# Causal attention stage on one Trainium2 core: LayerNorm and projections batch by batch, first stacks loaded between the two batches, three split buffers, and norms whose passes interleave

**Profiler page.** How to read it: one execution, slowest core, us unless ns; L and a number is a source line. 1 busy time by engine, 2 the same in 40 slices (tenths; PEclk the granted TensorE clock), 3 DMA queues, 4 the chain that set the end, 5 groups by cost and what they waited for, 6 DMA issues and landing times.

```text
span 5064.5 us, 170723 instructions
## 1 busy us (share of the span) xinstructions
PE 4870.0 (96%) x74512; PEld 3003.8 (59%) x74512; DVE 3852.2 (76%) x4912; ACT 3542.0 (70%) x5437; POOL 2698.4 (53%) x1417
## 2 busy tenths in 40 slices
PE   8899999999999999999999999995899999989999
PEld 5577777777777777777777777773222222244444
DVE  5888888888888888888888888863877777723333
ACT  1588888888888888888888887772466666644333
POOL 1877777777777777777777777753111111110000
PEclk8899999999999999999999999997799999989999
DMA  2011111111111111111111111113111121011111
GB/s 77 22 44 44 35 32 38 51 32 35 32 50 39 36 31 45 44 36 31 41 47 36 31 36 47 32 38 76 43 40 33 39 42 36 2 38 40 38 38 36
DMA packets 110086, 197.91 MB, mean 39 GB/s; under 512 B 25817, under 2 KB 37602, under 8 KB 108962
## 3 DMA queue, kind: packets, MB, share of 16 engines
q1 hardware_dynamic: 103914, 180.96, 14.0%
q10 hardware_dynamic: 5432, 6.03, 0.5%
HBM read 76.80 MB, written 10.62 MB: 17 GB/s over the span
## 4 chain that ended last, share of the span: by engine, by line
PE 88%; ACT 4%; DVE 3%; issue 2%; POOL 1%; DMA 1%; SPq 0%; ACTq 0%; POOLq 0%; DVEq 0%
PE D L1400 8%; PE D L1331 7%; PE D L1256 7%; PE D L1342 6%; PE D L1509 5%; PE D L1359 5%; PE D L1485 5%; PE D L1310 5%; PE D L1158 5%; PE D L1171 5%; PE D L1368 4%; PE D L1237 4%; PE D L1370 4%; PE D L1245 3%; PE D L1463 3%; PE D L1272 3%
## 5 line engine op out<-in xcount | busy, mean ns | idle before, releaser
L547 POOL TENSOR_TENSOR rn<-ss,mhalf 128x33 f32<-128x33 f32 (+2 forms) x198 | 1096.1, 5536 | 330.0 <-DVE ss L910 314.9
L1049 DVE TENSOR_REDUCE mxp<-D 128x2 f32<-128x1024 f32 (+3 forms) x640 | 672.2, 1064 | 221.2 <-PE D L1467 149.2
L551 POOL TENSOR_TENSOR hh<-hh,rr 128x1024 f32<-128x1024 f32 x192 | 365.8, 1905 | 404.5 <-DVE rr L962 404.5
L801 ACT ACTIVATE V<-D 128x1024 f32<-128x1024 f32 (+3 forms) x426 | 382.8, 899 | 207.5 <-PE D L1485 203.4
L1017 DVE TENSOR_TENSOR TOK<-D,wA 128x1024 f32<-128x1024 f32 x384 | 466.7, 1215 | 0.0
L908 DVE TENSOR_REDUCE ss<-TOK 128x32 f32<-128x2048 f32 x192 | 437.0, 2276 | 0.0
L1400 PE MATMUL D<-PTb,V 64*64 64x32 f32 x24576 | 406.4, 220 | 7.4 <-issue 5.8
L1400 PEld LDWEIGHTS D<-PTb,V 64*64 64x64 f32 x24576 | 381.8, 135 | 33.7 <-issue 9.5
L957 DVE TENSOR_REDUCE rs<-hh 128x16 f32<-128x1024 f32 x192 | 234.3, 1220 | 206.2 <-ACT hh L718 206.2
L746 ACT ACTIVATE V<-D 128x512 f32<-128x512 f32 x384 | 230.0, 599 | 218.9 <-PE D L1368 154.2
L555 POOL TENSOR_TENSOR XC<-XC,TOK 128x1024 f32<-128x1024 f32 x128 | 302.6, 2364 | 46.3 <-DVE TOK L1017 46.3
(11 more groups left out here) (243 smaller groups left out, 11364.7 us busy)
## 6 DMA issues: line engine op xcount, KB each, us to landing
V<-V SPq DMA_DIRECT2D x936, 64.0 KB, 2.0
V<-V SPq DMA_DIRECT2D x192, 192.0 KB, 2.5
XL<-xkeep_dram SPq DMA_DIRECT2D x8, 1536.0 KB, 11.4
RB<-watt_dram SPq DMA_DIRECT2D x12, 512.0 KB, 4.1
X<-watt_dram SPq DMA_DIRECT2D x12, 512.0 KB, 4.0
parts_dram<-hh SPq DMA_DIRECT2D x48, 128.0 KB, 2.4
RA<-parts_dram SPq DMA_DIRECT2D x12, 384.0 KB
X<-parts_dram SPq DMA_DIRECT2D x12, 384.0 KB
```

Of the source, the lines that this page charges most:

```text
L547: pool.tensor_tensor(rn[:, st % 2, lo:hi], ss[:, st % 2, lo:hi], mhalf[:, lo:hi], ALU.pow).then_inc(s["powed"], 1)
L551: pool.tensor_tensor(sh, sh, rr[:, :].unsqueeze(2).to_broadcast([P, HEADS, 64]), ALU.mult).then_inc(s["pnorm"], 1)
L801: act.activation(PTE[i % 3][:, 2 * hp:2 * hp + 2, 0:CH - r * P], pair_of(("S", i + LAG, hp))[:, :].rearrange("p (h n) -> p h n", h=2)[:, : ...
L1049: dve.tensor_reduce(mxp[:, 2 * hp:2 * hp + 2, qt, kc], pair_of(("F", at, hp))[:, :].rearrange("p (h n) -> p h n", h=2)[:, :, 0:keys], AX.X ...
```

**Starting point.**

| what | value |
|---|---|
| runs | 5069.82, 5063.08, 5062.56 us |
| median | 5063.08 us |
| the profiled execution | 5066.21 us, its span 5064.5 us |
| mean granted TensorE clock in it | 0.975 of full speed |
| TensorE busy | 96% of the span |
| VectorE, ScalarE, GpSimd busy | 76%, 70%, 53% |
| mean DMA rate | 39 GB/s |

**Computes.**

```python
x = x + L0_attn(layernorm(x))    # projections, a gated scan, a LayerNorm inside
x = x + L0_ffn(layernorm(x))     # six layers of local attention and feed-forward
x = x + L1_attn(layernorm(x))    # causal softmax attention, 16 heads of 8
x = x + L1_ffn(layernorm(x))     # mixture of experts: RMS norm, top 2 of 8 experts, and a shared one
```

**Change tried.**

1. **The norm interleaves.** In round i of `norm_tensor` and `norm_vector` come the mean and the subtraction of chunk i, the sum of squares of chunk i - 2 and the spread and the product of chunk i - 3. The spreads go to banks 4 and 5. All five norms use it. The helpers take a range of chunks (`lo`, `hi`) and a buffer for the squares.
2. **Batch by batch.** Norm 3 runs over chunks 0 to 3, these are projected and split, then the same for chunks 4 to 7. Its squares go to `qTb` (`SQC`), since the first stacks now fill `SQ` meanwhile.
3. **Three split buffers**: two in `hh` as before and one in `V3`.
4. **Group 0's first stacks move.** SyncE issues both its query stacks and its key stacks after the stores of chunk 3 and their landing, ahead of the stores of chunks 4 to 7. Before, the key stacks of group 0 were ScalarE's.
5. **A key stack is loaded with six DMAs of 8 rows** in place of three broadcast ones, for every group: 24 DMAs where there were 12.

```diff
-        SPL = hh[:, :, :].rearrange("p a n -> p (a n)").bitcast(bf16).rearrange("p (a q s n) -> p a q s n", a=2, q=2, s=3)
+        split = [hh[:, 3 * x:3 * x + 3, :] for x in range(2)] + [V3[:, 0:3, :]]
+        SPL = [r.rearrange("p a n -> p (a n)").bitcast(bf16).rearrange("p (q s n) -> p q s n", q=2, s=3) for r in split]
+        SQC = qTb[:, :].rearrange("p (a n) -> p a n", a=2)
...
-                    for row, times, part in ((0, 3, 0), (24, 2, 1), (40, 1, 2)):
-                        queue.dma_start(FK[p][j][64 * x + row:64 * x + row + 8 * times, :],
-                                        scr[1, p, hg * GH + 2 * j + x, part].unsqueeze(0).to_broadcast([times, HD, SEQ]))\
+                    for a, (_, part) in enumerate(TERMS):
+                        queue.dma_start(FK[p][j][64 * x + 8 * a:64 * x + 8 * a + 8, :], scr[1, p, hg * GH + 2 * j + x, part])\
...
+        def norm_tensor(pe, k, src, src_sem, src_at, sq=None, lo=0, hi=NC):
+            at = k * NC
+            sq = SQ if sq is None else sq
+            for i in range(lo, hi + 3):
+                if i < hi:
+                    pe.wait_ge(s[src_sem], src_at(i))
+                    if i >= 2:
+                        pe.wait_ge(s["centered"], at + i - 1)
+                    pe.matmul(PB[i % 2][:, :], mean_w, src(i), start=True, stop=True).then_inc(s["mean_ready"], 1)
+                if lo <= i - 2 < hi:
+                    c = i - 2
+                    pe.wait_ge(s["squared"], at + c + 1)
+                    if c >= 2:
+                        pe.wait_ge(s["var_copied"], at + c - 1)
+                    for j in range(NBLK):
+                        m = pe.matmul(PB[2 + c % 2][:, j:j + 1], sq[:, c % 2, j * P:(j + 1) * P], mean_w[:, 0:1],
+                                      start=True, stop=True)
+                    m.then_inc(s["var_ready"], 1)
+                if i - 3 >= lo:
+                    c = i - 3
+                    pe.wait_ge(s["rstd_ready"], at + c + 1)
+                    if c >= 2:
+                        pe.wait_ge(s["normed"], at + c - 1)
+                    for j in range(NBLK):
+                        m = pe.transpose(PB[4 + c % 2][:, j * P:(j + 1) * P], rstd[:, c % 2, j:j + 1].to_broadcast([P, P]), ident)
+                    m.then_inc(s["spread_ready"], 1)
...
+        def stores_done(engine, chunks):
+
+            for p in range(3):
+                engine.wait_ge(s[f"split_out{p}"], 96 * len(range(p, chunks, 3)))
...
-                        sp.dma_start(scr[qk, b, :, part, :, j * CH:(j + 1) * CH], SPL[:, c % 2, qk, part, :])\
-                          .then_inc(s[f"split_out{c % 2}"], 16)
-            for p in range(2):
-                sp.wait_ge(s[f"split_out{p}"], 16 * 6 * CB // 2)
-            load_first_queries(0)
+                        sp.dma_start(scr[qk, b, :, part, :, j * CH:(j + 1) * CH], SPL[c % 3][:, qk, part, :])\
+                          .then_inc(s[f"split_out{c % 3}"], 16)
+                if c == CB - 1:
+                    stores_done(sp, CB)
+                    load_first_queries(0)
+                    load_first_keys(sp, 0)
...
-            norm_scalar(act, K_ATT, lambda c: chunk(XC, c))
-            for c in range(NC):
+            for c in range(NC):
+                if c % CB == 0:
+                    norm_scalar(act, K_ATT, lambda c: chunk(XC, c), SQC, c, c + CB)
                 act.wait_ge(s["c_proj"], c + 1)
-                if c >= 2:
-                    act.wait_ge(s[f"split_out{c % 2}"], 96 * (c // 2))
+                if c >= 3:
+                    act.wait_ge(s[f"split_out{c % 3}"], 96 * (c // 3))
...
-            for p in range(2):
-                act.wait_ge(s[f"split_out{p}"], 16 * 6 * CB // 2)
-            load_first_keys(act, 0)
+            stores_done(act, CB)
             act.wait_ge(s["ones_ready"], 3)
             load_keys(act, 0)
...
-            norm_tensor(pe, K_ATT, lambda c: chunk(XR, c), "x2_ready", lambda c: c + 1)
-            for c in range(NC):
-                pe.wait_ge(s["normed"], K_ATT * NC + (c + 1 if c >= 2 else NC))
+            for c in range(NC):
+                if c % CB == 0:
+                    if c:
+                        pe.wait_ge(s["c_rest"], 2 * c)
+                        pe.wait_ge(s["c_vcopy"], c)
+                    norm_tensor(pe, K_ATT, lambda c: chunk(XR, c), "x2_ready", lambda c: c + 1, SQC, c, c + CB)
+                pe.wait_ge(s["normed"], K_ATT * NC + (c + 1 if c % CB >= 2 else c - c % CB + CB))
```

More of the change, by code:

```diff
@@ L285, in load_keys @@
                        .then_inc(s[f"stacks_in{p}"], 16)
-        def norm_tensor(pe, k, src, src_sem, src_at):
-            for c in range(NC):
-                pe.wait_ge(s[src_sem], src_at(c))
-                if c >= 2:
-                    pe.wait_ge(s["centered"], k * NC + c - 1)
-                pe.matmul(PB[c % 2][:, :], mean_w, src(c), start=True, stop=True).then_inc(s["mean_ready"], 1)
-            for c in range(NC):
[L294 to L344, removed]
+        def norm_tensor(pe, k, src, src_sem, src_at, sq=None, lo=0, hi=NC):
[24 more added lines that the diff above has]
+                    m.then_inc(s["spread_ready"], 1)
@@ new lines, in norm_vector @@
+        def norm_vector(dve, k, src, dst, after=None, rms=False, lo=0, hi=NC):
+            at = k * NC
+            for i in range(lo, hi + 3):
+                if i < hi:
+                    dve.wait_ge(s["mean_ready"], at + i + 1)
+                    dve.tensor_tensor(dst(i), src(i), PB[i % 2][:, :], ALU.subtract).then_inc(s["centered"], 1)
+                if lo <= i - 2 < hi:
+                    c = i - 2
+                    dve.wait_ge(s["var_ready"], at + c + 1)
+                    if c >= 2:
+                        dve.wait_ge(s["rstd_ready"], at + c - 1)
+                    dve.tensor_scalar(var_s[:, c % 2, :], PB[2 + c % 2][:, 0:NBLK], 1.0 + EPS_RMS if rms else 1.0,
+                                      EPS * EPS_RMS if rms else EPS, ALU.mult, ALU.add).then_inc(s["var_copied"], 1)
+                if i - 3 >= lo:
+                    c = i - 3
+                    dve.wait_ge(s["spread_ready"], at + c + 1)
+                    if rms:
+                        dve.scalar_tensor_tensor(chunk(XS, c), dst(c), mvec[:, 36:37], PB[4 + c % 2][:, :], ALU.mult, ALU.mult)\
+                           .then_inc(s["normed"], 1)
+                    else:
+                        dve.tensor_tensor(dst(c), dst(c), PB[4 + c % 2][:, :], ALU.mult).then_inc(s["normed"], 1)
+                    if after:
+                        after(c)
@@ L345, in norm_scalar @@
+        def norm_scalar(act, k, dst, sq=None, lo=0, hi=NC):
+            sq = SQ if sq is None else sq
+            for c in range(lo, hi):
                 act.wait_ge(s["centered"], k * NC + c + 1)
@@ L811, in copy_o @@
                 act.activation(oTs, PB[4], ACT.Copy).then_inc(s["o_copied"], 1)
-            for p in range(2):
-                act.wait_ge(s[f"split_out{p}"], 16 * 6 * CB // 2)
-            load_first_keys(act, 0)
+            stores_done(act, CB)
             act.wait_ge(s["ones_ready"], 3)
             load_keys(act, 0)
-            for p in range(2):
-                act.wait_ge(s[f"split_out{p}"], 16 * 6 * NC // 2)
+            stores_done(act, NC)
             load_first_keys(act, 1)
@@ L1024, in _ @@
             dve.wait_ge(s["x2_ready"], NC)
-            norm_vector(dve, K_ATT, lambda c: chunk(XR, c), lambda c: chunk(XC, c))
             for c in range(NC):
-                if c >= 2:
-                    dve.wait_ge(s[f"split_out{c % 2}"], 96 * (c // 2))
+                if c % CB == 0:
+                    norm_vector(dve, K_ATT, lambda c: chunk(XR, c), lambda c: chunk(XC, c), lo=c, hi=c + CB)
+                if c >= 3:
+                    dve.wait_ge(s[f"split_out{c % 3}"], 96 * (c // 3))
                 for qk in range(2):
                     dve.wait_ge(s["c_hi"], 2 * c + qk + 1)
-                    dve.tensor_tensor(REST[:, c % 2, qk, :], PB[(c % 2) * 3 + qk][:, :], SPL[:, c % 2, qk, 0, :],
+                    dve.tensor_tensor(REST[:, c % 2, qk, :], PB[(c % 2) * 3 + qk][:, :], SPL[c % 3][:, qk, 0, :],
                                       ALU.subtract).then_inc(s["c_rest"], 1)
@@ L1221, in _ @@
             pe.wait_ge(s["gated"], NC)
+            pe.wait_ge(s["silu_ready"], NC)
             norm_tensor(pe, 1, lambda c: chunk(XS, c), "gated", lambda c: c + 1)
@@ L1455, in first_pass @@
                 if hp == 1 and n == 0:
-                    pe.wait_ge(s[f"first_in{g % 2}"], 16 * 24 * (g // 2 + 1))
+                    pe.wait_ge(s[f"first_in{g % 2}"], 16 * 36 * (g // 2 + 1))
                 sem_name, count = released_by(("F", at, hp))
```

14 lines of the change are left out of this document (7 added, 7 removed).

**Forecast.** TensorE holds 88% of the chain; targeted were the low-clock norms (-23.0) and TensorE's idle wait at the causal attention's start (-37): -60.0 from the profiled 5066.2 gives 5006, median 3.1 below, 5003; range 4990 to 5034.

**After the run.** The kernel now needs 1.1% less time.

The change takes 5009.12 us (median; 5006.44 to 5013.19) beside 5063.84 us before (5062.56 to 5069.82): ratio 0.9887, 95% interval 0.9875 to 0.9898, 55 us faster. Forecast: 5003, range 4990 to 5034. The profiled execution took 5006.44 us, its span 5004.7.

What follows compares the result with a forecast made beforehand.

Steps and rivals of the forecast that it cites:

- Round of 2.14 us, clock at 1.00: Interleaved norms: TensorE sets the pace at full clock, 2.14 us a round; norm 0 takes 20 against 27.5, gain 7.5.
- Norm 1 bound by VectorE: Norm 1: two more VectorE operations per chunk make VectorE the limit, 2.95 us a round; 25.5 against 28.9, gain 3.4.
- ScalarE is late next: Norm 2: TensorE saves 7.5 us, but ScalarE's 16 copies into `XN` end at 135.9, so the gain is 3.6.
- Norm 4: Norm 4: 7.5 us as in norm 0, plus 1 if the first router matmuls find the clock high; gain 8.5.
- First store at +22.4, stores through at +37.4, loads through at +56.1, TensorE at +64.4: Attention's start, rebuilt from norm 3's start: first matmul at 3511 instead of 3548.6, 37.6 us earlier.
- Here the trace shows 12 broadcast loads landing late: Attention's start, old key loads: TensorE's wait ends 24.85 us after the last query issue began, put down to broadcast loads.
- The third buffer itself gains nothing I can find: Split buffers at the attention's start: a third one gains nothing, since the stores are bound by issuing.
- I take off 0.6 for a late small transfer: First to second attention pass: VectorE's work there stays unchanged; only 0.6 us is taken off the gain, leaving 37.
- Rival B: Second attention pass starved: the same bytes of stacks must move in less time, 16 us of gain go, 5019; chance 15%.
- A: Norms: the clock falls to 1.2 GHz after three rounds, +8 in place of -23, norm 3 loses 7; 5041; chance 13%.
- C: SyncE stuck in key loads between stores of chunks 3 and 4; loses from 3.0 us per issue; 5075 at 3.5; chance 5%.
- D: Attention's start: another semaphore holds it, so early loads buy nothing and only the norms gain; 5040; chance 2%.

Runs made afterwards that it cites:

- norms only: The kernel before with only the interleaved norms (and the wait for `silu_ready` ahead of norm 1): 5032.78 us, ratio 0.9935.
- rows-first run: The change, with chunk 0's negated-maxima transfers issued before the wait for the last stores and group 1's query stacks: 5012.57 us; repeated, 5005.04.
- both rows first: The change with a fourth split buffer, maxima of chunks 0 and 1 ahead of group 1's loads, group 1's keys on SyncE: 5002.06 us, ratio 0.9872.

**Why the prediction came out as it did.**

The time was inside the range and 6 us over the forecast. The sum of the profiled execution (-59.8 against -60.0) agrees better than its terms do, and part of that is luck:

- **Round of 2.14 us, clock at 1.00**: right. Norm 0 took 18.8 (20 forecast). The 27.5 before ran to the edge of a window: TensorE's first projection starts at 46.82, so it was 26.5, and the gain is 7.7. Behind it the projections also began at the full clock, one of the two bounds I had named; from norm 0's end to norm 1 that gave 0.7 us (23.5 to 22.9), and behind norm 1 the way to norm 2 became 1.1 shorter.
- **Norm 1 bound by VectorE**: right. It took 23.1 us, 25.5 forecast: VectorE is busy without a gap from 69.17 to 82.1, but a round is 2.57 us and not 2.95. The 28.9 before ended at a window's edge too (27.1 up to TensorE's next matmul), so it gained 4.0, 3.4 forecast.
- **Norm 2, "ScalarE is late next"**: wrong. The copies took the 10.4 us forecast (first at 109.72), but TensorE did not wait for the last of the 16: its first layer matmul started at 115.55, with the copies still running:

```profile
114.89 0.63 ACT L665 ACTIVATE XN<-XL 64x512 f32<-64x512 f32 x1
115.54 0.63 ACT L666 ACTIVATE XN<-XL 64x512 f32<-64x512 f32 x1
116.19 0.63 ACT L665 ACTIVATE XN<-XL 64x512 f32<-64x512 f32 x1
```

  I took the earlier trace rows's last copy before ScalarE's next operation for what released TensorE. Norm 2 gained 6.5, not 3.6.
- **Norm 4**: 7.1 of 8.5. The router matmuls stayed at the low clock; in norms only, their first microseconds were faster (11.79 us for the 64 against 13.66).
- **First store at +22.4, stores through at +37.4, loads through at +56.1, TensorE at +64.4** (from norm 3's start): measured 22.5, 38.4, 52.6 and 60.3. Most of the 4.1 is the 36 loads, 12.5 us against 16.2: 2.7 in the keys, the unknown I had named, and 1.0 in the queries. The 3.5 us for the low clock at norm 3's start had no row behind it; the norm of four chunks came out at 13.8, 14.6 forecast. The wait at chunk 7's split is where it was put, but TensorE was idle for only 5.45 us there, where I had said some 12.
- **"Here the trace shows 12 broadcast loads landing late"**: the earlier trace rows doesn't show that. The DMA that the wait is put down to is a query load (`OTb`), which has no broadcast. Broadcast keys in the early slot landed in time, and 8-row keys beside stores and other stacks took 15 us, so loads land late without the broadcast too. How much of the 24.85 us was the form stays open.
- **"The third buffer itself gains nothing I can find"**: wrong. It is 7.5 us at the first pass and 3.5 at norm 4. The prediction placed the wait for chunk 4's stores but did not ask where it would be with two buffers: at chunk 5's, one chunk of 3.8 us later, with further delays ahead of it.
- **"I take off 0.6 for a late small transfer"**: this is the step that failed; it measured 12.5. The prediction counted the stacks (by bytes, and ScalarE's issuing) and named the row transfers, but did not walk down SyncE's queue to them. Ahead of them stand a wait for chunk 7's stores (landed at 3503.5, while nine second-pass key loads of ScalarE, issued from 3484.5, moved too) and 15 loads, and all of that order was in the code. The issue came 11.6 us after the maxima, nearly the whole wait. Rival B (16 us, 15%) had the place and nearly the size, but the wrong cause: bytes, where the rows-first run shows order. I had also named the sign of it: a second pass over 42 us after the first would prove me wrong, and it was 53.
- What made up for it: 4.1 on the way to the first pass, 5.5 in norms 0 to 2 and their projections, 1.0 behind the second pass, 2.2 in the layers (chance).
- Rivals A, C and D fell: clock 0.90 to 1.00 in norms 0, 1, 2 and 4; 0.33 us per key issue against a turning point of 3.0, so the case of 2.0 per transfer didn't come about either; and the wait for chunk 7's split ended 41.7 us earlier behind norm 3 than the wait before.

**What to carry to other kernels.**

When a stage is brought forward, walk each queue down to every transfer that the next stage needs, the smallest too: what counts is what stands before it, and what is on the DMA engines when it is issued. Put small transfers that are needed soon ahead of waits and bulk loads for later. Gains before a point that a transfer fixes don't add up (here 9.5 and 29.9 made 30.3); remove the wait at that point first.

**What the runs showed that I had not expected.**

- A 3 KB transfer took 25 us from the end of its issue to its landing while stacks were moving (DMA share 0.76 and 0.51 of the two stretches), and again 25.0 in the repeated rows-first run, where the median store landed in 2.4.
- Loads of 8 rows are issued in a median of 0.295 us each on SyncE's queue; broadcast ones, of 8 to 24 rows, in 0.64.
- The six layers, with the same code in all kernels, took 3308.6 to 3319.0 us. Two profiles of one kernel, the change, differ by 7.4 of these 10 us. From 190 to 210 us the granted clock was 1.00 in both of them, and 0.83 in that of both rows first, so this stretch is not what sets the two apart; what does is not shown. Up to 10 us of such a difference have nothing to do with an edit elsewhere.
